# Two graph-attention layers on one core: loads of the start reordered, the second layer's weight scores made between the layers

**Profiler page.** One profiled execution on the slowest core, in us unless ns is written; L12 is line 12 of the kernel. 1 busy time (PEld: TensorE's weight loads), 2 busy tenths in 40 slices (PEclk: granted clock), 3 DMA queues, 4 the chain that ended last, 5 costly groups with the idle time before them and its releaser, 6 DMA issues.

```text
span 1098.0 us, 32505 instructions
## 1 busy us (share of the span) xinstructions
PE 1064.1 (97%) x13096; PEld 919.5 (84%) x13096; DVE 920.5 (84%) x1834; ACT 766.9 (70%) x621; POOL 1.6 (0%) x8
## 2 busy tenths in 40 slices
PE   5979999999999999999999999999999999999996
PEld 2439999999999999999454459999999999998442
DVE  3868999999999999998796158889887998878676
ACT  1169999999999999990344269877887778763451
POOL 0000000000000000000000000000000000000000
PEclk9999999999999999999999999999999999999999
DMA  8871111111111111100421110000001000101312
GB/s 337 332 312 41 41 41 41 41 41 41 41 41 41 41 41 41 40 13 21 135 78 63 55 58 21 26 35 21 21 21 40 22 21 21 38 4 40 115 74 81
DMA packets 21125, 70.61 MB, mean 64 GB/s; under 512 B 2848, under 2 KB 3744, under 8 KB 16384
## 3 DMA queue, kind: packets, MB, share of 16 engines
q1 hardware_dynamic: 20992, 68.66, 17.1%
HBM read 60.07 MB, written 8.59 MB: 63 GB/s over the span
## 4 chain that ended last, share of the span: by engine, by line
PE 92%; DVE 4%; DMA 3%; issue 1%; ACT 0%; SPq 0%; DVEq 0%; POOL 0%
PE psum L1009 54%; PE psum L1001 12%; PE psum L972 7%; PE psum L1005 6%; PE psum L1077 4%; PE psum L1141 3%; PE psum L1118 2%; DMA arena<-adjT 2%; PE psum L1042 2%; DMA feat<-xT 1%; DVE near L619 1%; PE psum L952 1%; PE psum L1153 1%; PE psum L1147 1%; DVE wa L575 0%
## 5 line engine op out<-in xcount | busy, mean ns | idle before, releaser
L442 ACT ACTIVATE arena<-arena,thr_unit 128x1024 uint8<-128x1024 f32 (+1 forms) x464 | 672.7, 1520 | 104.9 <-PE psum L1009 81.8
L1009 PE MATMUL psum<-arena 128*128 128x100 bf16 (+1 forms) x9216 | 637.8, 225 | 3.2 <-DVE arena L673 2.5
L1009 PEld LDWEIGHTS psum<-arena 128*128 128x128 fp8e4 x9216 | 603.1, 96 | 6.3 <-issue 6.1
L691 DVE SCALAR_TENSOR_TENSOR arena<-arena,near 128x512 uint32<-128x512 uint32 (+1 forms) x512 | 276.6, 550 | 8.2 <-ACT arena L442 4.2
L1001 PE MATMUL psum<-arena 128*128 128x200 bf16 x1536 | 241.5, 250 | 6.1 <-DVE arena L673 6.1
L1005 PE MATMUL psum<-arena,near 128*128 128x100 bf16 x1536 | 228.1, 207 | 0.0
L707 DVE TENSOR_SCALAR arena<-arena 128x256 uint32<-128x256 uint32 (+1 forms) x416 | 142.0, 341 | 33.7 <-DVE arena L691 4.2
L1001 PEld LDWEIGHTS psum<-arena 128*128 128x128 fp8e4 x1536 | 147.0, 96 | 7.0 <-issue 6.8
L717 DVE TENSOR_REDUCE num<-psum 128x132 f32<-128x396 f32 (+1 forms) x256 | 130.2, 561 | 26.5 <-PE psum L1009 20.0
L1005 PEld LDWEIGHTS psum<-arena,near 128*128 128x128 fp8e4 x1536 | 146.9, 96 | 0.0
L972 PE MATMUL psum<-w_proj,feat 128*128 128x512 f32 x256 | 114.5, 603 | 11.5 <-DMA feat<-xT 11.5
(11 more groups left out here) (73 smaller groups left out, 453.4 us busy)
## 6 DMA issues: line engine op xcount, KB each, us to landing
arena<-adjT SPq DMA_DIRECT2D x16, 1024.0 KB, 10.7
arena<-rows SPq DMA_DIRECT2D x16, 1024.0 KB, 4.7
arena<-rows SPq DMA_DIRECT2D x16, 512.0 KB, 3.5
feat<-xT SPq DMA_DIRECT2D x4, 1024.0 KB, 12.1
arena<-x SPq DMA_DIRECT2D x16, 256.0 KB, 2.8
x_keep<-arena SPq DMA_DIRECT2D x16, 256.0 KB, 2.1
arena<-x_keep SPq DMA_DIRECT2D x16, 256.0 KB, 2.6
out<-arena SPq DMA_DIRECT2D x16, 256.0 KB, 2.1
```

The lines of the kernel that those rows point to most:

```text
L442: nc.scalar.activation(firsts(lay, t).bitcast(u8), row(lay, s % 2), ACT.Identity, bias=thr_unit[:, s % 2, 0, t:t + 1], scale=BIG)\
L691: nc.vector.scalar_tensor_tensor(out=tile, in0=tile, scalar=SIGNS, in1=near(lay, s, t).bitcast(u32), op0=ALU.bitwise_xor, op1=ALU.bitwise_ ...
L1009: last = nc.tensor.matmul(bank_out(lay, it, m, m + 1), tile[:, at], src[:, m, :], start=(first and m == 0), stop=(t == T - 1), skip_group_ ...
```

**Timings so far.**

- time, median of 3 (us): 1098.66 (1098.43 to 1100.61)
- the profiled execution's own time (us): 1099.86
- its span (us): 1098.0
- busy, TensorE / VectorE / ScalarE: 97% / 84% / 70%
- granted TensorE clock: 0.995
- copy of one values tile by ScalarE (L430), mean: 0.594 us

**Task.**

```python
# layer 0: 16 heads of 32; layer 1: 8 heads of 64, then a four-layer MLP on its output
seq = (x @ W_seq).reshape(N, H, DH)
score1 = einsum('nhd,d->hn', seq, a1)          # layer 1: a1 and a2 per head
score2 = einsum('nhd,d->hn', seq, a2)
scores = leaky_relu(score1[:, :, None] + score2[:, None, :], 0.2)
attn = softmax(scores masked by adj, axis=-1)
hidden = einsum('hij,jhd->ihd', attn, seq).reshape(N, D_IN)
x = layernorm(x + elu(hidden @ W_out + b_out)) # layer 1: x + MLP(elu(hidden))
```

**Modification.** The second layer's weights and their two score vectors, 1.5 MB together, are no longer loaded ahead of the adjacency: the weights follow it, and the vectors are loaded at the layer boundary, ahead of the residual's x. VectorE makes the second layer's weight scores after the boundary's norm instead of among the adjacency conversions. ScalarE's queue now loads the first tile of x (with a semaphore of its own), the first layer's two small vectors, and the rest of the first chunk; TensorE begins on the first tile alone.

```diff
@@ block.sync
             sp.dma_start(w_proj[:, 0, :, :], w_seq.rearrange("(k p) n -> p k n", p=P)).then_inc(w_in[0], 16)
-            for v, src in enumerate((a1_0, a2_0)):
-                sp.dma_start(a_bc[:, v, 0:L0.DH], src.partition_broadcast(P)).then_inc(a_in[0], 16)
-            for c in range(4):
+            for c in range(1, 4):
                 sp.dma_start(featT[:, 4 * c:4 * c + 4, :, :].rearrange("p t k n -> p (t k n)"),
                              xT[:, c, :]).then_inc(x_in[c], 16)
-            sp.dma_start(w_proj[:, 1, :, :], w_heads.rearrange("(k p) n -> p k n", p=P))\
-                .then_inc(w_in[1], 16)
-            for v, src in enumerate((a1_1, a2_1)):
-                sp.dma_start(a_bc[:, 2 + v, :], src.partition_broadcast(P)).then_inc(a_in[1], 16)
             for t in range(T):
...
                 if t == 11:
-                    sp.wait_ge(S["l1", "wa_made"], 1)
                     sp.wait_ge(S["l0", "a_rows_out"], 64)
                     load_row(L0, 0, 0)
...
+            sp.dma_start(w_proj[:, 1, :, :], w_heads.rearrange("(k p) n -> p k n", p=P))\
+                .then_inc(w_in[1], 16)
             sp.wait_ge(S["l0", "v_ready"], T)
...
             sp.wait_ge(S["l0", "acc_ready"], BANKS * UNITS)
+            for v, src in enumerate((a1_1, a2_1)):
+                sp.dma_start(a_bcs[1][:, v, :], src.partition_broadcast(P)).then_inc(a_in[1], 16)
             for t in range(T):
                 if t >= 2:
                     sp.wait_ge(resid_in[t % 2], 16 * (t // 2))
@@ block.scalar
+            first = featT[:, 0:4, :, :].rearrange("p t k n -> p (t k n)")
+            act.dma_start(first[:, 0:D], xT[:, 0, 0:D]).then_inc(x_first, 16)
+            for v, src in enumerate((a1_0, a2_0)):
+                act.dma_start(a_bcs[0][:, v, :], src.partition_broadcast(P)).then_inc(a_in[0], 16)
+            act.dma_start(first[:, D:], xT[:, 0, D:]).then_inc(x_in[0], 16)
@@ block.vector
-            convert(0, 1)
+            convert(0, 3)
             copy_scores(L0)
-            convert(1, 3)
+            convert(3, 4)
             factors(L0)
-            scores_of_weights(L1, 1, lambda: convert(3, 5))
-            convert(5, 13)
+            convert(4, 13)
             attention(L0, "start")
             convert(13, T)
...
             normed(3, std_made, x1_made)
+            scores_of_weights(L1, 1)
             copy_scores(L1)
             factors(L1)
@@ block.tensor
             pe.wait_ge(w_in[0], 16)
+            pe.wait_ge(x_first, 16)
+            v_of(L0, 0)
             pe.wait_ge(x_in[0], 16)
-            for t in range(3):
+            for t in range(1, 3):
                 v_of(L0, t)
```

More of the change, by code:

```diff
@@ L158, in gat_kernel @@
         flat = arena[:, :]
-        wprod = flat[:, ROW0 // 4:ROW0 // 4 + N]
-        a_bc = flat[:, ROW0 // 4 + N:ROW0 // 4 + 2 * N].rearrange("p (v n) -> p v n", v=4)
+        wprods = [flat[:, o:o + N] for o in (ROW0 // 4, 16384)]
+        a_bcs = [flat[:, o:o + 2 * n].rearrange("p (v n) -> p v n", v=2) for o, n in ((15360, L0.DH), (15360, D))]
         resid = flat[:, 0:T * D].rearrange("p (t d) -> p t d", t=T)
@@ L175, in gat_kernel @@
         x_in = [sem(f"x_in_{c}") for c in range(4)]
+        x_first = sem("x_first")
         w_in = [sem(f"w_in_{i}") for i in range(3)]
@@ L562, in link, with scores_of_weights @@
                 dve.wait_ge(dve_order, ordered[0])
-            def scores_of_weights(lay, i, between=lambda: None):
+            def scores_of_weights(lay, i):
+                wprod, a_bc = wprods[i], a_bcs[i]
                 dve.wait_ge(w_in[i], 16)
@@ L573, in scores_of_weights @@
                         w_proj[:, i, :, :].rearrange("p k n -> p (k n)").rearrange("p (g l) -> p g l", l=length),
-                        a_bc[:, 2 * i + v, 0:length].unsqueeze(1).broadcast_to([P, groups, length]), ALU.mult))
+                        a_bc[:, v, 0:length].unsqueeze(1).broadcast_to([P, groups, length]), ALU.mult))
                     last = nc.vector.tensor_reduce(
@@ L579, in scores_of_weights @@
                         link(last)
-                        between()
                     else:
```

**Estimate beforehand.** TensorE, 97% busy, was taken to set the end, with the start stage and layer boundary movable. 1098.7 less 8.9 at the start plus 0.8 at the boundary gave 1090.6 us, range 1087.8 to 1094.0.

**After the run.** Run time stayed within half a per cent, down by 0.32%.

The changed kernel takes 1095.74 us (median, 1094.40 to 1097.51) against 1099.01 of the kernel before, timed again beside it: ratio 0.9968, 95% interval 0.9958 to 0.9979. It is 3.3 us faster, where 8.1 were forecast; the time lies above the range. One of the nine executions of the kernel before took 2218.68 us and does not enter the ratio. The span of the profiled execution fell from 1098.0 to 1093.4 us, with a mean granted clock of 0.997.

What follows compares the result with a forecast made beforehand.

Steps and rivals of the forecast that it cites:

- early start of TensorE: Start stage: beginning near 6.5 us instead of 11.49, TensorE ends its values near 68.1 instead of 73.12, 5.0 us earlier.
- The starting time: Start stage: the first weights land 5.3 us after their issue, so TensorE starts near 6.5 us.
- second step: Before first attention: adjacency through before values end; only last copy (0.6) and small build (1.1) remain, operands at 69.8, not 78.72.
- the forecast's other 3.9 us: Between values and first attention: the part of the 8.9 us gain beyond the 5.0, from VectorE having operands ready sooner.
- All later work was to shift along: After the first attention operands: all later work is TensorE's and moves earlier with the 8.9 us gain.
- The boundary: Between the layers: the second layer's 9.2 us of weight scores fit into VectorE's 19.97 us wait.
- worst case: Layer boundary: the two 256 KB broadcasts hold the residual by all of 15.2 us, giving 1105.0 us; slower had chance 0.03.
- the charge: Layer boundary: two broadcasts ahead of x may hold the first residual tiles, 0.8 us added.

**Why the prediction was wrong in size and right in direction.**

**The main cause.** The kernel became 3.3 us faster (ratio 0.9968) and not 8.1, because the early start of TensorE brought nothing. The forecast took it that TensorE, once it had the first tile of x, would run on without a gap, so that the values would end 5.0 us earlier, near 68.1. In fact it started at 8.03 us, made one tile, and stood still from 13.61 to 17.23 until the rest of the first chunk landed. The scores began at 24.29 us against 24.20 before, and the values ended at 73.21 against 73.12. That term of 5.0 us measured -0.1. With the ScalarE loads put back on SyncE's queue, and the rest of the change kept, the kernel took 0.9947 of the time before; with those loads alone added to the kernel before, 1.0008 (there the adjacency would have hidden an earlier start).

**Why the rest was late.** The forecast read only when the first weights and the first tile would land, and not what stood between the first tile and the rest. Two vectors stood there, read out to all partitions in small packets, and SyncE's queue was moving megabytes of x at the same time. Between 5.2 and 12.96 us ScalarE's queue moved 331 packets but only 0.30 MB, while SyncE's moved 456 packets and 2.34 MB. When SyncE's other chunks were held back, the same queue in the same order delivered the vectors at 9.41 us instead of 12.96 and the rest at 11.16 instead of 17.18. The Trainium skill, "DMA: Bandwidth & Descriptors", section "Queues, rings and completion order", says that each DMA engine goes round robin between the queues it has work for, packet by packet; 331 and 456 packets beside nearly eightfold bytes agree with it.

**The starting time.** TensorE was put at 6.5 us, from the 5.3 us that the weights took to land before. They took 7.3 with ScalarE's loads moving beside them (5.2 with these put back): 1.5 us of the 5.0 were gone already. The Trainium skill, "DMA: Bandwidth & Descriptors", section "Issuing engines are not separate DMA queues", says that loads issued by different engines run on the same 16 DMA engines and interleave; the slower weights agree with it.

**A second step that did not hold.** The forecast put the attention's operands at 69.8 us, 8.9 earlier: with the adjacency through by 68.1, only the copy of the last values and the last small build were to remain. The adjacency was through at 67.8. But VectorE then has mask steps and the build for six more tiles to do first; before the change the first attention product came 7.58 us after the last adjacency conversion began (79.17 and 71.59). That conversion now began at 66.58, so by the same 7.58 us the attention could not have begun before about 74.2 (an estimate), 5.0 us earlier than before, even with TensorE on time. With the two vectors moved back behind the weights, so that x came in time, the values ended at 70.36 and 69.99 us in two profiles, and the attention still waited for VectorE until 72.77 and 73.67, which is 7.58 and 7.60 us after its last conversion began.

**What was right.** The attention began at 75.38 us, 3.8 earlier than before, and this is the forecast's other 3.9 us: the pause of TensorE between the values and the first attention fell from 6.05 to 2.18 us, because the last adjacency conversion began at 66.58 us instead of 71.59 and VectorE had all but the last small build done when the last values were copied. That the term came in full owes something to the miss above: with values at 68.1 VectorE would have been late.

**A gain that was not forecast.** All later work was to shift along by the same amount. From the first attention product to that of the second layer were 573.20 us before and 572.50 after, so that the second layer's attention began 4.5 us earlier and the span shrank by 4.6. The granted clock behind the pause was 0.50 and 0.62 in the first two stretches of 3 us before, and 0.62 and 0.81 after; in five kernels whose clock stayed at 1.00 there, the same way took 571.0 to 571.2 us.

**The boundary.** The forecast put the weight scores of the second layer into idle time of VectorE, and that was so: 10.81 us of idle time were left behind them, they ended 7.1 us before TensorE asked for them, and making them three times over delayed the kernel by about 12.2 us for 18.6 us of added work. It also charged 0.8 us for the two broadcasts ahead of the residual, and named 15.2 us as the worst case. They landed in 4.2 us, and the first residual sum moved from 529.36 to 524.88 us, the same 4.48 us as the operation ahead of it: the charge was nil.

**Was the forecast gain there to be had?** In time, yes, but not by the forecast's sum. With the two vectors back behind the weights and the score rows stored after the seventh adjacency load, TensorE ran from 8.17 us to the scores without a pause, and the kernel took 0.9907 of the time before, 10.1 us less. The attention began at 72.52, 6.65 us earlier and not 8.9; another 2.2 us came behind it, where the way to the second layer's attention took 571.04 us instead of 573.20, at a clock that did not fall. So the direction and the places of the gain were right; the arrival of the rest of the first chunk and VectorE's work behind the adjacency were mis-sized.

What stays open is what makes executions of one kernel differ. The 4.6 us between the profiled executions became 3.3 between the medians, since the profiled execution of the kernel before lay 0.85 us above its median and that of the changed kernel 0.47 below. The other executions of the changed kernel had mean granted clocks of 0.993 to 0.997, and where two kernels with the same loads of x were profiled, the two tiles after the pause took 8.83 us instead of 7.13; but the changed kernel's own executions were profiled only once.

**What to carry to other kernels.**

When the first piece of a load is split off to start an engine early, follow the second piece too: the early start is worth only what the engine can go on doing, and here it was a pause of 3.6 us. Moving loads to another queue did not get them out of the way of the big transfers here: 0.30 MB in small packets took 7.8 us beside them, so many small packets are a poor thing to put ahead of anything urgent. Before a stage's gain is added up, list every load that the next step needs, and the place of each in its queue; and do the same for the engine that comes next, for all that it still has to do after the wait that you remove (here 5.9 us of VectorE's work behind its last conversion, from 72.82 to 78.72 before the change, and not 1.1).

**What was not expected of the hardware.**

The pauses of TensorE can cost more than their length. The windows of the kernel before (stretch, its us, then busy us and count of PE, PEld, DVE, ACT and POOL, the granted clock, DMA share, GB/s), after a pause of 6.05 us:

```profile
79.00:82.00 3.00, 2.83 (x29) 2.73 (x30) 3.00 (x5) 3.00 (x3) 0.00 (x0) 0.50 0.00 0
82.00:85.00 3.00, 3.00 (x40) 2.91 (x39) 2.85 (x7) 3.00 (x2) 0.00 (x0) 0.62 0.03 5
```

of the changed kernel, after 2.18 us:

```profile
76.00:79.00 3.00, 3.00 (x41) 2.93 (x39) 3.00 (x8) 3.00 (x2) 0.00 (x0) 0.62 0.57 216
79.00:82.00 3.00, 3.00 (x51) 2.96 (x49) 2.15 (x4) 3.00 (x3) 0.00 (x0) 0.81 0.00 0
```

and of the kernel with the two vectors back on SyncE's queue and the score rows stored later, after 2.15 us:

```profile
76.00:79.00 3.00, 3.00 (x56) 3.00 (x54) 2.14 (x5) 3.00 (x3) 0.00 (x0) 1.00 0.02 5
```

A granted clock of 0.50 is the lower level, 1.2 GHz, and values between are a stretch partly at 2.4. After 2.18 us of pause the clock fell in the changed kernel, after 2.15 us it did not in five others, nor after 2.42 us with the two vectors back on SyncE's queue; after 3.64 us and more it fell in each of four profiles. The way from the first attention product to the second layer's took 572.3 to 573.2 us where the clock fell and 571.0 to 571.2 where it did not. At the start, after a pause of 3.62 us, the next two tiles took 7.13 us at a granted clock of 1.00, and after 3.52 us 9.76, with 0.50 from 16 to 20 us. What decides between these was not settled. As a size: with the vectors back on SyncE's queue one execution took 1090.86 us at a mean clock of 0.999 and four took 1093.75 to 1094.23 at 0.994 to 0.995, a difference as large as what the whole change brought.
